# Second cross attention: turning the rounded weights by DMA crossbar transposes, in a loop body of 48 heads

**Profile.** How to read it: one execution, slowest core, us unless ns; L and a number is a source line. 1 busy time by engine, 2 the same in 40 slices (tenths; PEclk the granted TensorE clock), 3 DMA queues, 4 the chain that set the end, 5 groups by cost and what they waited for, 6 DMA issues and landing times.

```text
span 1042.3 us, 18549 instructions
## 1 busy us (share of the span) xinstructions
PE 917.7 (88%) x6466; PEld 566.1 (54%) x6466; DVE 714.0 (69%) x1490; ACT 460.9 (44%) x747; POOL 343.2 (33%) x365
## 2 busy tenths in 40 slices
PE   7799889999996787778777898989899799989997
PEld 4466665444655454444445454564796466844443
DVE  4978772544499999999996978644112501399998
ACT  3343323110048999999996345631133246210000
POOL 4243121010146566666663712004104537310002
PEclk9988898999998899999998998979899899699999
DMA  9200002000000000000000005246314225000001
GB/s 287 29 1 1 1 22 75 1 0 1 0 1 1 2 2 0 0 0 0 0 0 29 1 1 142 74 127 150 118 51 136 66 70 153 1 0 0 0 0 40
DMA packets 54275, 41.28 MB, mean 40 GB/s; under 512 B 17569, under 2 KB 52028, under 8 KB 54220
## 3 DMA queue, kind: packets, MB, share of 16 engines
q1 hardware_dynamic: 52684, 36.36, 12.6%
q0 software_dynamic: 1536, 4.20, 1.2%
HBM read 33.20 MB, written 7.34 MB: 39 GB/s over the span
## 4 chain that ended last, share of the span: by engine, by line
PE 60%; DVE 23%; issue 9%; ACT 4%; DVEq 2%; another core or an unknown queue 1%; DMA 1%; POOL 1%; SPq 0%; ACTq 0%; POOLq 0%
PE psum L443 6%; PE psum L950 6%; PE psum L941 5%; DVE xn L2032 4%; PE psum L480 3%; PE psum L1531 3%; PE psum L593 2%; PE psum L609 2%; PE psum L956 2%; PE psum L447 2%; PE psum L1221 2%; DVE am L1103 2%; PE psum L1974 2%; PE psum L1813 2%; PE psum L1774 2%
## 5 line engine op out<-in xcount | busy, mean ns | idle before, releaser
L1041 POOL TENSOR_SCALAR arena<-arena 128x1024 f16<-128x1024 f32 x128 | 134.0, 1047 | 95.5 <-ACT arena L1015 92.5
L1103 DVE TENSOR_REDUCE am<-psum 128x1024 f32 (+1 forms) x128 | 154.9, 1212 | 8.7 <-PE psum L941 8.6
L1015 ACT ACTIVATE arena<-psum,am 128x1024 f32<-128x1024 f32 x128 | 143.0, 1125 | 10.3 <-DVE am L1103 8.2
L950 PE MATMUL psum<-identh,arena 128*128 128x128 f16 x1024 | 81.9, 225 | 37.2 <-DVE xn L1108 36.3
L950 PEld LDWEIGHTS psum<-identh,arena 128*128 128x128 f16 x1024 | 63.0, 100 | 94.3 <-issue 61.5
L1974 PE MATMUL psum<-arena,cT 128*128 x512 | 110.9, 379 | 3.3 <-DVE xn L2032 2.8
L317 POOL TENSOR_TENSOR rstd<-ve,neg_half 128x1 f32<-128x1 f32 x64 | 39.3, 619 | 221.1 <-DVE ve L307 220.8
L2032 DVE SCALAR_TENSOR_TENSOR xn<-psum,small,xn 128x256 f32<-128x256 f32 x248 | 102.2, 477 | 4.9 <-DVE xn L2032 2.2
L941 PE MATMUL psum<-arena 96*128 96x512 bf16 x256 | 78.9, 392 | 11.6 <-ACT arena L1015 8.8
L1974 PEld LDWEIGHTS psum<-arena,cT 128*128 128x128 f16 x512 | 50.0, 98 | 63.8 <-DVE xn L2032 4.0
L1008 ACT ACTIVATE arena<-psum,m 128x1024 bf16<-128x1024 f16 x64 | 71.7, 1120 | 2.4 <-PE psum L950 2.4
(11 more groups left out here) (341 smaller groups left out, 1856.4 us busy)
## 6 DMA issues: line engine op xcount, KB each, us to landing
hT<-in_L_ffn_expert_masks SPq DMA_DIRECT2D x32, 256.0 KB, 2.8
arena<-in_L_ffn_w_gate SPq DMA_DIRECT2D x2, 1408.0 KB
arena<-in_L_ffn_w_up SPq DMA_DIRECT2D x2, 1408.0 KB
arena<-in_L_ffn_w_down SPq DMA_DIRECT2D x2, 1408.0 KB
moe_in<-xT SPq DMA_DIRECT2D x2, 1024.0 KB, 6.8
hT<-moe_in SPq DMA_DIRECT2D x4, 512.0 KB, 5.2
moe_out<-arena SPq DMA_DIRECT2D x16, 128.0 KB, 1.7
weights<-in_L_ffn_w SPq DMA_DIRECT2D x2, 640.0 KB, 6.8
```

The source lines that it names most:

```text
L950: mm = pe.transpose(bank[:, k * P:(k + 1) * P], Y1[:, hm % 2, k * P:(k + 1) * P], identh)
L1015: act.activation(PE1[:, h % 2, :], scores, ACT.Exp, bias=am[:, bass.ds(n, 1)], accum_out=qs[:, bass.ds(n, 1)]).then_inc(sig("p1_ready"), 1)
L1041: pool.tensor_scalar(Y1[:, n % 2, :], PE1[:, n % 2, :], 255.0, 1024.0, ALU.mult, ALU.add)\
L1103: dve.tensor_reduce(am[:, bass.ds(n, 1)], psum[:, 2 * SCORES[h]:2 * SCORES[h] + 2, :], AX.XY, ALU.max, negate=True)\
```

**Starting point.**

| | us |
|---|---|
| median of 3 runs | 1039.25 |
| lowest and highest | 1035.27, 1040.14 |
| the profiled execution: its time, its span | 1044.17, 1042.3 |
| busy in the span: TensorE, VectorE, ScalarE, GpSimd | 917.7, 714.0, 460.9, 343.2 |
| mean granted TensorE clock, share of full | 0.937 |

**Task.**

```python
def _L1_xattn_ref(x, cond, Wq, bq, Wkv, bkv, Wp, bp):
    q = (x @ Wq + bq).reshape(1, B * N, H, hd)
    kv = (cond @ Wkv + bkv).reshape(1, -1, 2, H, hd)
    ...
    q = _fq_sym(q, axis=-1)
    k = _fq_sym(k, axis=-1)
    v = _fq_sym(v, axis=2)
    attn = jnp.einsum('bhqd,bhkd->bhqk', q, k)
    attn = jax.nn.softmax(attn.astype(jnp.float32), axis=-1)
    attn = _fq_unsigned(attn, axis=-1)      # round to 0..255 steps of the row's largest weight
    out = jnp.einsum('bhqk,bhkd->bhqd', attn, v)
    out = jnp.transpose(out, (0, 2, 1, 3)).reshape(B, N, C)
    return out @ Wp + bp
```

**Change tried.** The fp16 weights no longer go through TensorE and PSUM. The SP queue issues one DMA transpose for each head, from one of four SBUF buffers of weights into one of eight buffers of turned weights. These keep their added 1024; it is taken out inside the product with V by four more matmuls for each head, of a constant -1024 matrix (`m1024`) with sums of pairs of V blocks. The outputs of four heads lie in one PSUM bank and are copied together. The product with V trails the scores by seven heads. 32 heads are written out ahead of a loop of two passes over a body of 48 heads, so that the three score pairs always go round evenly.

```diff
-        m1024 = sb("m1024", [1])
+        m1024 = sb("m1024", [P], FP16)
...
-        PE1, Y1 = a.tile([2, T]), a.tile([2, T], FP16)
-        PT1, V1 = a.tile([2, NB, P], BF16), a.tile([NB, D], BF16)
+        PE1 = a.tile([2, T])
+        V1, V1_pairs = a.tile([NB, D], FP16), a.tile([NB // 2, D], FP16)
+        PT_SLOTS, Y_SLOTS = 8, 4
...
-        SCORES = [0, 1, 2] * 5 + [1]
-        SCORE_BANKS, TB = 6, 2
-        LAG_T, LAG_V = 3, 4
+        SCORE_PAIRS, BODY = 3, 3 * H
+        SCORE_BANKS, OUT_HEADS = 6, 4
+        LAG_V = 7
...
# TensorE, one step
-                    for k in range(NB):
-                        mm = pe.transpose(bank[:, k * P:(k + 1) * P], Y1[:, hm % 2, k * P:(k + 1) * P], identh)
-                    mm.then_inc(sig("t1_full"), 1)
...
-                    for k in range(NB):
-                        mm = pe.matmul(psum[:, SCORE_BANKS + hm % TB, 0:HD], PT1[:, hm % 2, k, :],
-                                       V1[:, k, hm * HD:(hm + 1) * HD], start=(k == 0), stop=(k == NB - 1))
+                    wait_turned(pe, j, c)
+                    if c % OUT_HEADS == 0:
+                        wait_out_copied(pe, j, c)
+                    at, part = c % OUT_HEADS * HD, slice(c % H * HD, (c % H + 1) * HD)
+                    o = out_bank(c)[:, at:at + HD]
+                    for k in range(0, NB, 2):
+                        pe.matmul(o, PT1[:, c % PT_SLOTS, k, :], V1[:, k, part], start=(k == 0), stop=False)
+                        pe.matmul(o, m1024, V1_pairs[:, k // 2, part], start=False, stop=False)
+                        mm = pe.matmul(o, PT1[:, c % PT_SLOTS, k + 1, :], V1[:, k + 1, part], start=False, stop=(k == NB - 2))
                     mm.then_inc(sig("v1_done"), 1)
...
# ScalarE, one step
-                if m is not None and by_act(hm):
-                    wait_step(act, "t1_full", m)
-                    wait_step(act, "v1_done", m + -2)
-                    act.activation(PT1[:, hm % 2, :, :], psum[:, SCORE_BANKS + hm % TB, :].bitcast(FP16), ACT.Identity,
-                                   bias=m1024).then_inc(sig("pt1_by_act"), 1)
...
# GpSimd, one step
-                wait_step(pool, "t1_full", n - 2)
-                pool.tensor_scalar(Y1[:, n % 2, :], PE1[:, n % 2, :], 255.0, 1024.0, ALU.mult, ALU.add)\
+                if n >= Y_SLOTS:
+                    pool.wait_ge(turned((n - Y_SLOTS) % H), 16 * ((n - Y_SLOTS) // PT_SLOTS + 1))
+                pool.tensor_scalar(Y1[:, n % Y_SLOTS, :], PE1[:, n % 2, :], 255.0, 1024.0, ALU.mult, ALU.add)\
                     .then_inc(sig("y1_ready"), 1)
...
# VectorE, ahead of the loop and one step
+            dve.tensor_tensor(V1_pairs, V1[:, 0::2, :], V1[:, 1::2, :], ALU.add).then_inc(sig("v1_pairs_ready"), 1)
...
-                if m is not None:
+                if m is not None and c % OUT_HEADS == OUT_HEADS - 1:
                     wait_step(dve, "v1_done", m)
-                    dve.tensor_copy(xn_flat[:, bass.ds(m * HD, HD)], psum[:, SCORE_BANKS + hm % TB, 0:HD])\
-                       .then_inc(sig("o1_copied"), 1)
-                m, hm = trails(i, h, LAG_T)
-                if m is not None and not by_act(hm):
-                    wait_step(dve, "t1_full", m)
-                    wait_step(dve, "v1_done", m + -2)
-                    dve.tensor_scalar(PT1[:, hm % 2, :, :], psum[:, SCORE_BANKS + hm % TB, :].bitcast(FP16), 1024.0, None,
-                                      ALU.subtract).then_inc(sig("pt1_by_dve"), 1)
+                    dve.tensor_copy(xn_flat[:, bass.ds((m + -(OUT_HEADS - 1)) * HD, OUT_HEADS * HD)],
+                                    out_bank(c)[:, 0:OUT_HEADS * HD]).then_inc(sig("o1_copied"), 1)
...
# SP, new; called first in loads_ff1
+        def turns1(sp):
+            for n in range(NS):
+                wait_step(sp, "y1_ready", n)
+                wait_step(sp, "v1_done", n - PT_SLOTS)
+                sp.dma_start_transpose(PT1[:, n % PT_SLOTS, :, :], Y1[:, n % Y_SLOTS, :]).then_inc(turned(n % H), 16)
```

More of the change, by code:

```diff
@@ L235, in build @@
         stack += [over.tile([H, SPLIT], BF16) for _ in range(5)]
-        PE1, Y1 = a.tile([2, T]), a.tile([2, T], FP16)
-        PT1, V1 = a.tile([2, NB, P], BF16), a.tile([NB, D], BF16)
+        PE1 = a.tile([2, T])
+        V1, V1_pairs = a.tile([NB, D], FP16), a.tile([NB // 2, D], FP16)
         qf, kf = (hT[:, 2 * i:2 * i + 2, :].rearrange("p a (b d) -> p (a b) d", d=D) for i in range(2))
         vT = hT[:, 4:6, :]
+        PT_SLOTS, Y_SLOTS = 8, 4
+        PT1 = hT[:, 0:4, :].rearrange("p a n -> p (a n)").bitcast(FP16).rearrange("p (s k q) -> p s k q", s=PT_SLOTS, k=NB)
+        Y1 = hT[:, 4:6, :].rearrange("p a n -> p (a n)").bitcast(FP16).rearrange("p (s n) -> p s n", s=Y_SLOTS)
         vqT = sg.rearrange("p a b -> p (a b)").bitcast(BF16).rearrange("p (a b) -> p a b", a=DC)
@@ L826, in build, with trails, row_tile @@
         NS = NB * H
-        SCORES = [0, 1, 2] * 5 + [1]
-        SCORE_BANKS, TB = 6, 2
-        LAG_T, LAG_V = 3, 4
+        SCORE_PAIRS, BODY = 3, 3 * H
+        SCORE_BANKS, OUT_HEADS = 6, 4
+        LAG_V = 7
         TILE_LAGS = [LAG_V + 1, LAG_V + 3, LAG_V + 5]
         def core(eng, body, lag):
[L835 to L846, removed]
+            first = NS % BODY
+            for c in range(first):
+                body(0, c)
+            with eng.Fori(0, NS // BODY) as j:
+                for c in range(first, first + BODY):
+                    body(j, c)
+            for c in range(NS, NS + lag):
+                body(0, c)
+        def trails(j, c, lag):
+            c -= lag
+            if isinstance(j, int) and not 0 <= c < NS:
                 return None, None
-            return n, (h - lag) % H
+            return j * BODY + c, c
+        def row_tile(j, c):
+            return j * (BODY // H) + c // H
         def wait_step(eng, name, n):
@@ L853, in wait_step, with turned, wait_turned, wait_out_copied @@
                 eng.wait_ge(sig(name), n + 1)
[L855 to L862, removed]
+        def turned(h):
+            return sig(f"pt1_slot{h % PT_SLOTS}_landed")
+        def wait_turned(eng, j, c):
+            eng.wait_ge(turned(c), j * (16 * BODY // PT_SLOTS) + 16 * (c // PT_SLOTS + 1))
+        def wait_out_copied(eng, j, c):
+            k = c // OUT_HEADS - 1
+            if not isinstance(j, int) or k > 0:
+                eng.wait_ge(sig("o1_copied"), j * (BODY // OUT_HEADS) + k)
+        def score_banks(c):
+            return slice(2 * (c % SCORE_PAIRS), 2 * (c % SCORE_PAIRS) + 2)
+        def out_bank(c):
+            return psum[:, SCORE_BANKS + c // OUT_HEADS % 2, :]
         xn_flat = xn.rearrange("p t d -> p (t d)")
@@ L933, in xa1_pe, with step @@
             pe.wait_ge(ring_v.evacuated, v_done)
-            def step(i, h):
-                n, _ = trails(i, h, 0)
+            pe.wait_ge(sig("v1_pairs_ready"), 1)
+            def step(j, c0):
+                n, c = trails(j, c0, 0)
                 if n is not None:
-                    back = next(b for b in range(1, H) if SCORES[(h - b) % H] == SCORES[h])
-                    wait_step(pe, "p1_ready", n + -back)
+                    wait_step(pe, "p1_ready", n + -SCORE_PAIRS)
                     for g in range(2):
-                        mm = pe.matmul(psum[:, 2 * SCORES[h] + g, :], QT[0:SPLIT, h, bass.ds(i * P, P)],
-                                       KT[0:SPLIT, h, g * HALF:(g + 1) * HALF], start=True, stop=True)
+                        mm = pe.matmul(psum[:, score_banks(c), :][:, g, :], QT[0:SPLIT, c % H, bass.ds(row_tile(j, c) * P, P)],
+                                       KT[0:SPLIT, c % H, g * HALF:(g + 1) * HALF], start=True, stop=True)
@@ L943, in step @@
                     mm.then_inc(sig("s1_full"), 1)
-                m, hm = trails(i, h, LAG_T)
+                m, c = trails(j, c0, LAG_V)
                 if m is not None:
-                    wait_step(pe, "y1_ready", m)
-                    wait_step(pe, "o1_copied", m + -TB)
-                    bank = psum[:, SCORE_BANKS + hm % TB, :].bitcast(FP16)
-                    for k in range(NB):
-                        mm = pe.transpose(bank[:, k * P:(k + 1) * P], Y1[:, hm % 2, k * P:(k + 1) * P], identh)
-                    mm.then_inc(sig("t1_full"), 1)
@@ L952, in step @@
-                m, hm = trails(i, h, LAG_V)
-                if m is not None:
-                    wait_turned(pe, i, h, LAG_V)
-                    for k in range(NB):
-                        mm = pe.matmul(psum[:, SCORE_BANKS + hm % TB, 0:HD], PT1[:, hm % 2, k, :],
-                                       V1[:, k, hm * HD:(hm + 1) * HD], start=(k == 0), stop=(k == NB - 1))
+                    wait_turned(pe, j, c)
+                    if c % OUT_HEADS == 0:
+                        wait_out_copied(pe, j, c)
@@ L1001, in xa1_act, with step @@
                                               bank[0:SPLIT, :].rearrange("p (h k) -> p h k", h=8), ACT.Copy))
-            def step(i, h):
```

(37 more changed lines are left out.)

**Outcome.** The edit saved 3.0% of the run time.

| | before | after |
|---|---|---|
| median, us | 1038.08 (4 runs) | 1006.87 (4 runs) |
| lowest and highest | 1035.27, 1040.14 | 1001.26, 1008.87 |
| ratio | | 0.9704, 95% interval 0.9663 to 0.9745 |
| the profiled execution: time, span | 1044.17, 1042.3 | 1008.87, 1007.1 |

The gain is 31 us. The profiled spans differ by 35.2 us because the profiled execution of before lay 6.1 us above its median, that of after 2.0 us.

A forecast was written before the change was run, and what follows sets the result against it. VectorE was to bound the 128-head loop at about 165 us; 10 us of waits and 10 us for the trailing product with V made 185 instead of 218, 33 us less: 1006 us, likeliest 1008, between 992 and 1085.

The forecast's parts named there:

- VectorE at 165 us plus 10 us of waits as the bound of the loop: Loop of 128 heads: VectorE's row maxima, 154.9 us, and some 10 us of copies and steps bound it; waits add 10.
- Ten us for a longer tail: End of the loop: 10 us added because the product with V trails further behind and the last transposes must land.
- A transpose that lands within about 4 us changes nothing: Four weight buffers in the loop: latency up to about 4 us costs nothing; beyond 5.75 us slower than before.
- the strongest way to a slower kernel: Loop's transposes land or follow so late that they set pace: 7.5 us latency, about 1100 us; slower 0.32.
- TensorE stays below the pace because it does less: TensorE in the loop: trades eight transposes for four short matmuls a head, so stays below VectorE's pace of about 165 us.

**Why the prediction was right in its sum and wrong on what sets the new pace.**

The forecast was 1008 us; 1006.87 were measured, 31 us below the kernel before. The main cause is what the forecast named: the change takes evictions of the turned weights off VectorE (64 x 683 ns) and ScalarE (64 x 1,120 ns), which were both busy for some 95% of the loop. With the like of these evictions put back as idle work beside the DMA transposes the kernel took 1043.16 us, 0.5% above the kernel before, and ScalarE was again busy for 95% of the loop: nothing of the gain is left without the freed time. How it divides between the two engines was not tried. The new loop body of 48 heads with evenly used score pairs gave nothing by itself: alone in the kernel before it took 1043.4 us against 1036.73. How far the gain goes is set by SP's queue of transposes, which the forecast did not price.

**VectorE at 165 us plus 10 us of waits as the bound of the loop: wrong.** This step failed. SP's queue sets the pace. A DMA transpose of 128 x 1,024 fp16 values keeps it for 1.29 us and the next follows 0.1 us later; with a few of up to 2.2 us among them they start 1.44 us apart on average, and only 7 of the 127 gaps between them are longer than 0.15 us, while VectorE is busy for 161.5 of 192 us. The loop takes 180.5 us from the first to the last exponential, 1.42 us a head. Four runs bear it out:

- Seven weight buffers instead of four: 1006.52 us, no change, so it is a rate and not a latency.
- One of the two score matmuls left out: 1007.12 us, no change, so it is not TensorE.
- Only half of each transpose, with VectorE's work as it was: 998.31 us; the instruction took 1.22 us instead of 1.29 and the loop fell to 1.36 us a head, so it is not VectorE.
- One transpose for two heads, with the same bytes, more buffers and a longer lag: 990.59 us, at 201 instead of 180 GB/s, so the DMA engines were not at their limit, though the trace shows them busy all the time.

**Ten us for a longer tail: too much.** The forecast added them because the product with V trails further behind. From the start of the last exponential to the next stage it is 32.7 us, and was 30.2: 2.5 us. The loop saves 34.4 us, where the forecast's 165 + 10 against 218 made it 43. The two errors cancel, and so the sum came out: 31.9 us saved in the stage against 33 foretold. That is luck. It is luck too that the queue's usual 1.38 us a head lies next to the 1.37 us that the forecast's 175 us make for each of 128 heads.

**A transpose that lands within about 4 us changes nothing: right for its latency as far as the runs go, and not enough.** It landed 3.3 us after its issue (median), against 2.9 us for a plain load of as many bytes. The forecast named as the strongest way to a slower kernel that a transpose lands late, or that its successor can follow only late, at 2.14 us a head in its example. The successor was what came to bind, at 1.38 us. That is above VectorE's pace and below the 1.69 us of the kernel before, so the kernel gained, but less than VectorE would have allowed. A plain load of as many bytes keeps SP's queue for 0.37 us, as the traces of both kernels show (median of 32): in this the transpose costs 3.5 times as much, and in the landing hardly more.

The Trainium skill (Advanced Engine Details and Errata, X-Bar Transpose (TRN2)) says that "TRN2 transpose DMAs are as fast as regular DMAs"; in latency the trace nearly agrees, with 3.3 us against 2.9, in the time on the issuing queue it does not, with 1.29 us against 0.37. The Trainium skill (VectorE: DVE Perf Modes, The three transpose paths) gives 1309 ns for a 128 x 128 crossbar transpose; here an instruction with eight such blocks follows the one before it in 1.38 us, so eight of them don't run one after another at that price, and the measurement decides.

**TensorE stays below the pace because it does less: right on the loop's pace, wrong on the reason.** Its busy time stayed at 168.1 of 192 us, more than VectorE's 161.5, since its granted clock stood at 0.50 in the loop and a score matmul took 612 ns instead of 392. That cost nothing here, as the run with half of the scores shows; where one transpose served two heads it was the busiest engine, with 143.7 of 150 us.

**What to carry to other kernels.**

When work moves from an engine to a DMA queue, price the queue in two ways: how late a transfer lands, which buffers hide, and how soon the next can follow, which they don't. An issuing queue is full when its instructions start as far apart as one lasts together with its waits (1.44 us against 1.33 + 0.1 here); the table of busy times leaves the queue out. One merged row of the timeline does not show it: with the evictions' work put back, 97 transposes also stand in one row, though they start 1.71 us apart. A wait for a landing does not tell a slow queue from a late landing; more buffers do, since behind a slow queue the wait only moves on to the consumer.

**What the runs showed of the hardware.**

- A crossbar transpose from SBUF to SBUF held SP's queue for 1.22 us with four blocks of 128 x 128 fp16, 1.29 us with eight, about 2.4 us with sixteen (shortest 1.71). It is not a jam of the transfers: the first one of eight blocks, on an empty queue, took 1.36 us, and with the evictions' work put back, at a slower pace of 1.71 us a head, it was still 1.28. A plain load of 256 KB, the bytes of eight blocks, held the queue for 0.37 us. What the time consists of, and why sixteen blocks cost nearly twice eight, stays open.
- The DMA share in the table of windows reached 1.03 at 180 GB/s and 1.15 at 201 GB/s: a share of one is not a ceiling there.
- TensorE's granted clock stood at its lower level, 1.2 GHz, for the whole loop wherever the turning went through DMA, with TensorE busy for 88% of the time in the changed kernel. It had fallen as the loop began, from 1.00 at 341 to 345 us by way of 0.82 at 345 to 349 us, with TensorE busy for 1.5 of those last 4 us. Where TensorE turned the weights itself, the loop began at the same level (0.50 at 345 to 349 us) and was back at 2.4 GHz from 353 us on (0.98 on average in 377 to 529 us), with 78% busy. Why the clock rose in one loop and not in the other was not tried.
